# Moving the weighted sum of gathered expert rows from VectorE to GpSimd, with a second copy of `merged`

**Profile.** How to read it: one execution, slowest core, us unless ns; L and a number is a source line. 1 busy time by engine, 2 the same in 40 slices (tenths; PEclk the granted TensorE clock), 3 DMA queues, 4 the chain that set the end, 5 groups by cost and what they waited for, 6 DMA issues and landing times.

```text
span 14572.8 us, 84997 instructions
## 1 busy us (share of the span) xinstructions
PE 5827.2 (40%) x22424; PEld 2418.2 (17%) x22424; DVE 7946.3 (55%) x23864; ACT 2374.1 (16%) x2909; POOL 8237.2 (57%) x8225
## 2 busy tenths in 40 slices
PE   6766722746225612756225612756225610010000
PEld 2313111221111201231111201231111200000000
DVE  4454975435756793435756793435756792056001
ACT  2222401213112301213112301213112300000000
POOL 0000047770477756771477756771477756777776
PEclk6776755567566755577666655677666755555555
DMA  2022002121012001212012001212012000001000
GB/s 38 15 30 40 1 9 41 20 35 24 13 22 47 15 11 25 38 33 28 13 22 47 15 11 28 35 34 26 13 22 47 15 11 16 13 16 19 13 13 15
DMA packets 611342, 337.68 MB, mean 23 GB/s; under 512 B 348580, under 2 KB 560884, under 8 KB 610676
## 3 DMA queue, kind: packets, MB, share of 16 engines
q1 hardware_dynamic: 348712, 197.50, 7.9%
q0 software_dynamic: 262144, 134.74, 6.4%
HBM read 283.21 MB, written 48.43 MB: 23 GB/s over the span
## 4 chain that ended last, share of the span: by engine, by line
POOL 37%; DVE 25%; PE 18%; issue 13%; DMA 4%; SPq 2%; ACT 2%; ACTq 0%; DVEq 0%; POOLq 0%
POOL got L174 37%; PE ps L1266 3%; PE ps L1231 3%; DVE ps L1377 3%; DVE ps L1353 3%; DVE a_part L1356 2%; PE ps L1251 2%; DVE a_rd L1386 1%; DMA qk_parts<-a_parts 1%; PE ps L1283 1%; DMA v_rows<-a_qf 1%; DVE merged L192 1%; PE ps L558 1%; SPq L1049 1%; DVE p_hot L1528 1%
## 5 line engine op out<-in xcount | busy, mean ns | idle before, releaser
L174 POOL DMA_INDIRECT got<-in_L_ffn_expert_v,expert x8192 | 8232.1, 1005 | 6305.4 <-DVE expert L1571 3404.0
L1231 PE MATMUL ps<-a_ka,a_qa 96*128 96x512 bf16 (+3 forms) x2816 | 1329.0, 498 | 1499.8 <-SPq L133 744.8
L1318 ACT ACTIVATE a_ex<-ps 128x1024 f32<-128x1024 f32 (+3 forms) x1408 | 1337.0, 965 | 2666.9 <-DVE ps L1377 1049.7
L189 DVE TENSOR_TENSOR got<-got,wt 128x1024 f32<-128x1024 f32 x256 | 314.0, 1226 | 2637.2 <-DMA got<-in_L_ffn_expert_v,expert 2614.9
L1356 DVE TENSOR_REDUCE a_part<-ps 128x1 f32<-128x512 f32 (+3 forms) x1792 | 1060.6, 630 | 587.9 <-PE ps L1231 297.7
L1637 PE MATMUL ps<-ident,merged 128*128 128x128 f32 x128 | 34.6, 381 | 3098.6 <-DVE merged L192 1861.7
L1251 PE MATMUL ps<-a_qa,a_ka 99*128 99x512 bf16 (+3 forms) x2816 | 1052.1, 453 | 178.7 <-ACT a_ex L1318 112.0
L1266 PE MATMUL ps<-a_ex,a_va 128*32 128x512 f32 (+3 forms) x5632 | 922.0, 736 | 8.7 <-ACT a_ex L1318 8.7
L320 PE MATMUL ps<-ident,ln_y 128*128 128x128 f32 x584 | 134.6, 421 | 1724.2 <-DVE ln_y L312 1724.2
L1377 DVE SCALAR_TENSOR_TENSOR ps<-yT,a_al,ps 128x512 f32<-128x512 f32 x1024 | 713.0, 750 | 78.7 <-PE ps L1251 76.5
L1231 PEld LDWEIGHTS ps<-a_ka,a_qa 96*128 96x128 bf16 x2816 | 281.6, 105 | 2756.1 <-DVE a_part L1353 951.4
(11 more groups left out here) (322 smaller groups left out, 10377.0 us busy)
## 6 DMA issues: line engine op xcount, KB each, us to landing
got<-in_L_ffn_expert_v,expert POOLq DMA_INDIRECT x8192
qk_parts<-a_parts SPq DMA_DIRECT2D x32, 768.0 KB, 14.3
a_qa<-qk_parts SPq DMA_DIRECT2D x96, 256.0 KB, 13.7
a_ka<-qk_parts SPq DMA_DIRECT2D x96, 256.0 KB, 15.3
qk_parts<-a_parts SPq DMA_DIRECT2D x128, 96.0 KB, 3.6
a_qa<-qk_parts SPq DMA_DIRECT2D x24, 512.0 KB, 28.3
a_ka<-qk_parts SPq DMA_DIRECT2D x24, 512.0 KB, 32.4
e_w<-in_L_ffn_W SPq DMA_DIRECT2D x64, 128.0 KB
```

Of the source, the lines that this page charges most:

```text
L174: pool.indirect_dma_start(self.got[slot][:, j, :], None, self.a["L3_ffn_expert_v"], bass.IndirectOffsetOnAxis(self.expert[:, i, col:col + ...
L189: dve.tensor_tensor(rows, rows, self.wt[:, i, hs, :].rearrange("p h k -> p (h k)").unsqueeze(2) .broadcast_to([P, RG, HD]), ALU.mult).then ...
L1231: last = pe.matmul(bank[:, 0:width], qa[0:KT, h, qt * P:(qt + 1) * P], ka[0:KT, h, ch * HALF:ch * HALF + width], start=True, stop=True)
L1318: act.activation(ex[:, 2 * (n // 2 % 2) + pair, :, 0:width], ps[:, 2 * (n % 2):2 * (n % 2) + 2, 0:width], ACT.Exp, scale=0.25).then_inc(s[ ...
```

**Timings so far.**

| | before |
|---|---|
| time, median of 3 runs | 14586.42 us (14576.81 to 14590.27) |
| the profiled execution's own time / its span | 14574.52 us / 14572.8 us |
| TensorE busy | 5827.2 us (40%) |
| VectorE busy | 7946.3 us (55%) |
| ScalarE busy | 2374.1 us (16%) |
| GpSimd busy | 8237.2 us (57%), 8225 instructions |
| chain that ended last | POOL 37%, DVE 25%, PE 18%, issue 13%, DMA 4% |

**Computes.**

```python
h = (x @ W_in.T).reshape(B, T, H, HD)                       # H = 8 heads, HD = 32
scores_a = jnp.einsum('bthd,hsd->bths', h, keys_a)          # 128 scores each
scores_b = jnp.einsum('bthd,hsd->bths', h, keys_b)
top_a_s, top_a_i = jax.lax.top_k(scores_a, K)               # K = 16
top_b_s, top_b_i = jax.lax.top_k(scores_b, K)
...
top_scores, top_pos = jax.lax.top_k(prod_s_flat, K)         # 16 of the 256 sums
top_expert_idx = jnp.take_along_axis(prod_i_flat, top_pos, axis=-1)
top_weights = jax.nn.softmax(top_scores, axis=-1)
sel_v = expert_v[top_expert_idx]                            # 16 rows of 32 floats per head
activation = jax.nn.sigmoid(jnp.einsum('bthd,d->bth', h, u_shared))[..., None]
weighted_v = jnp.einsum('bthk,bthkd->bthd', top_weights, sel_v)
merged = (activation * weighted_v).reshape(B, T, Dm)
proj = merged @ W_out.T                                     # then a layer norm over proj
```

**Modification.** GpSimd now does the weighing too. After the gathers of group n it waits for those of group n - 1 and for the tile's weights, multiplies the 32 rows by their weights, halves them by three additions within the slot (16 rows of each head to 8, 4, 2), and adds the last two into `merged`. VectorE weighs nothing, and the table of assumed times that placed its weighing is gone. `merged` has a copy for even and one for odd layers. There are 3 slots of gathered rows in place of 5.

```diff
-SLOTS = 5
+SLOTS = 3
...
-        self.merged = sb("merged", [P, T, D])
+        self.merged = sb("merged", [P, 2, T, D])
...
-    def weigh(self, dve):
...
-        dve.tensor_tensor(rows, rows, self.wt[:, i, hs, :].rearrange("p h k -> p (h k)").unsqueeze(2)
-                          .broadcast_to([P, RG, HD]), ALU.mult).then_inc(s["rows_weighed"], 1)
-        dve.wait_ge(s["rows_weighed"], self.weighed)
-        dve.tensor_reduce(self.merged[:, t, HD * HG * part:HD * HG * (part + 1)].rearrange("p (h d) -> p h d", d=HD),
-                          rows.rearrange("p (h k) d -> p h d k", k=KP), AX.X, ALU.add).then_inc(s["rows_used"], 1)
...
+    def weigh(self, pool, n):
+
+        s, slot = self.sem, n % SLOTS
+        i, part = n // GPT, n % GPT
+        layer, t = i // T, i % T
+        rows = self.got[slot][:, :, :]
+        byhead = rows.rearrange("p (h k) d -> p h k d", k=KP)
+        if part == 0:
+            pool.wait_ge(s["weights_done"], i + 1)
+        pool.wait_ge(s[f"gathered{slot}"], 16 * RG * (n // SLOTS + 1))
+        pool.tensor_tensor(rows, rows, self.wt[:, i % RING, HG * part:HG * part + HG, :].rearrange("p h k -> p (h k)").unsqueeze(2)
+                           .broadcast_to([P, RG, HD]), ALU.mult).then_inc(s["rows_summed"], 1)
+        self.sums += 1
+        for k in (8, 4, 2):
+            pool.wait_ge(s["rows_summed"], self.sums)
+            pool.tensor_tensor(byhead[:, :, 0:k, :], byhead[:, :, 0:k, :], byhead[:, :, k:2 * k, :],
+                               ALU.add).then_inc(s["rows_summed"], 1)
+            self.sums += 1
+        pool.wait_ge(s["rows_summed"], self.sums)
+        if t == 0 and part == 0 and layer >= 2:
+            pool.wait_ge(s["layers_read"], self.read_after[layer - 2])
+        d0 = HD * HG * part
+        pool.tensor_tensor(self.merged[:, layer % 2, t, d0:d0 + HD * HG].rearrange("p (h d) -> p h d", d=HD),
+                           byhead[:, :, 0, :], byhead[:, :, 1, :], ALU.add).then_inc(s["rows_used"], 1)
...
-            for n in range(GPT * tiles0, GPT * (tiles0 + N)):
+            g0, g1 = GPT * tiles0, GPT * (tiles0 + N)
+            for n in range(g0, g1):
                 k.gather(pool, n)
+                if n > g0:
+                    k.weigh(pool, n - 1)
+            k.weigh(pool, g1 - 1)
...
             for i in range(N):
-                while k.weighed < GPT * (tiles0 + i - RING + 1):
-                    k.weigh(dve)
                 choose(i)
...
-            while k.weighed < GPT * (T * layer + q1):
-                k.weigh(dve)
             dve.wait_ge(s["results_ready"], N)
```

More of the change, by code:

```diff
@@ L53 @@
         "table_ready", "v_scored", "weights_ready")
-FLIGHT = ("indices_ready", "gathered0", "gathered1", "gathered2", "gathered3", "gathered4", "rows_weighed", "rows_used",
-          "stage_done", "stage_open", "loaded")
-SLOTS = 5
+FLIGHT = ("indices_ready", "weights_done", "gathered0", "gathered1", "gathered2", "rows_summed", "rows_used",
+          "layers_read", "stage_done", "stage_open", "loaded")
+SLOTS = 3
 HG = 2
@@ L62 @@
 RING = 2 * T
[L63 to L66, removed]
 class Core:
@@ L113, in open @@
         self.loads = 0
[L114 to L117, removed]
+        self.chosen = self.sums = self.finishes = 0
+        self.read_after = {}
     def unique(self, name):
@@ L1340, in _ @@
                 for e in plan:
-                    k.pass_time(dve, PLAN_US[variant] / len(plan))
                     if e[0] == "max":
@@ L1578, in choose @@
                 link(dve.reciprocal(zt[:, 3, :], zt[:, 2, :]))
-                link(dve.tensor_tensor(wt, wt, zt[:, 3, :].unsqueeze(2).broadcast_to([P, HP, KP]), ALU.mult))
+                dve.tensor_tensor(wt, wt, zt[:, 3, :].unsqueeze(2).broadcast_to([P, HP, KP]),
+                                  ALU.mult).then_inc(s["weights_done"], 1)
+                dve.wait_ge(s["weights_done"], tiles0 + i + 1)
                 dve.sem_inc(s["weights_ready"], 1)
-            k.clock += 25.0
             for i in range(N):
-                while k.weighed < GPT * (tiles0 + i - RING + 1):
-                    k.weigh(dve)
                 choose(i)
-                k.clock += 35.0
-                k.sent()
-                k.pass_time(dve, 4.0)
     k.loads = k.loading(NL)
@@ L1637, in _ @@
                     last = pe.transpose(ps[:, t % 4, c * P:(c + 1) * P],
-                                        k.merged[:, t, c * P:(c + 1) * P], k.ident[:, :])
+                                        k.merged[:, layer % 2, t, c * P:(c + 1) * P], k.ident[:, :])
                 last.then_inc(s["transposed"], 1)
@@ L1682, in _ @@
             dve.scalar_tensor_tensor(out=xv, in0=pv.rearrange("p t n -> p (t n)"), scalar=0.5, in1=xv,
-                                     op0=ALU.mult, op1=ALU.add)
-            k.allowed = GPT * (T * (layer + 1) + q1)
-            k.pass_time(dve, 25.0)
+                                     op0=ALU.mult, op1=ALU.add).then_inc(s["layers_read"], 1)
+            k.finishes += 1
+            k.read_after[layer] = k.finishes
     k.loads = k.loading(3)
@@ L1706, in layout @@
     return r
-EARLY = ((coupling_ffn, 85.0), (lambda k: attention(k, 0), 92.0), (coupling_ffn, 85.0), (expert_ffn, 93.0),
-         (lambda k: attention(k, 1), 138.0))
-LATE = ((expert_ffn, 93.0), (lora_ffn, 58.0), (lambda k: attention(k, 2), 88.0), (lora_ffn, 58.0))
+EARLY = (coupling_ffn, lambda k: attention(k, 0), coupling_ffn, expert_ffn, lambda k: attention(k, 1))
+LATE = (expert_ffn, lora_ffn, lambda k: attention(k, 2), lora_ffn)
 AHEAD = 6
 def layers(k, stages):
[L1717 to L1721, removed]
+    for stage in stages:
         stage(k)
```

**Outcome.** Faster: a run takes 3.4% less time than it did.

| | before | after |
|---|---|---|
| median | 14588.42 us (14576.81 to 14603.27, 8 runs) | 14095.4 us (14089.19 to 14120.14, 8 runs) |
| ratio | | 0.9664, 95% interval 0.9653 to 0.9674 |
| span of the profiled execution | 14572.8 us | 14065.6 us |
| VectorE busy | 7946.3 us | 7314.7 us |
| GpSimd busy | 8237.2 us (57%) | 9421.3 us (67%) |

A forecast was written before the change was run, and what follows sets the result against it. GpSimd was taken to bound the kernel nearly from end to end: 1972 us start + 10725 gathers with gaps + 1382 passes + 120 remaining idleness = 14200 us, range 13980 to 14620.

The forecast's parts named there:

- GpSimd's account closes over the whole kernel: Kernel before: GpSimd's start, gathers, issue gaps, index waits and slot waits make 14537 us of the 14573 us span.
- The five GpSimd passes: GpSimd's added weighing, 1984 elements a group: estimated 5.4 us a group, 1382 us in all, on the engine setting the end.
- The gathers were priced unchanged at 10725 us: GpSimd's gathers with issue gaps over 256 groups: entered in the forecast sum as 10725 us.
- the sum's miss: Whole kernel: the forecast sum was 1972 + 10725 + 1382 + 120 = 14200 us.
- Idleness of GpSimd: GpSimd's waits for indices and slots after its start: 1840 us forecast to shrink to about 120 us.
- all 408 us of slot waits: GpSimd's waits for slots VectorE had not freed: the second `merged` was to end all 408 us.
- The relief of VectorE: VectorE, freed of weighing and fixed waits: 400 to 500 us a two-layer cycle, six tenths on the path, indices just in time.
- 430 us of waiting for indices in a cycle: GpSimd in a two-layer cycle before the change: some 430 us of about 3270 us is waiting for indices.
- The other side: Passes at 8 us a group, from mutual waits and shared SBUF reads: GpSimd alone needs 14850 us; chance of slower 0.18.
- three slots in place of five cost nothing: Slots of gathered rows: cutting five to three costs nothing, as only two are in use at a time.

**Why the prediction was right.**

The prediction named 14200 us in a range of 13980 to 14620 us and faster; measured is 14095.4 us.

**What sets the time.** The claim was that GpSimd's account closes over the whole kernel. It does: after the change 1958.6 us before the first gather, 104 us of idleness, 10634 us of gathers with their gaps and 1339 us of weighing, 14035 us of a span of 14066 us. The cycle below is that of two layers, of which the kernel has four: a quarter of GpSimd's gathers, gaps and weighing, plus its idleness in one cycle.

**The price.** The five GpSimd passes were put at 5.4 us a group, 1382 us; they took 5.23 us, 1339 us, and all of it stood on the engine that sets the end. When all passes but the last small addition were left out, some 1230 us, the kernel ran in 13238.7 us, 857 us less: the rest came back as waits for indices. The gathers were priced unchanged at 10725 us and took 92 us less, 69 us of it in the gathers themselves; this is over half of the sum's miss against 14035 us. VectorE's weighing had slowed them: with it left out of the kernel before they fell from 8232.1 to 8120.5 us, and with it put beside GpSimd's weighing they rose from 8156.2 to 8247.7 us. The forecast left out the 31 us behind GpSimd's last pass (14035 to 14066 us), and the median lies another 30 us above the profiled span; both worked the other way.

**The gain, and the main cause.** Idleness of GpSimd was forecast to fall from 1840 to 120 us and fell to 104 us. The main cause is that VectorE no longer stands still for gathers at places that a table of assumed times had fixed in its program, 299 us of each cycle. Standing there it delayed the choosing of the indices for which GpSimd then idled. VectorE's weighing work, 198 us a cycle, is the smaller part of the same delay. Three measurements show it:

- Before the change, with VectorE's work left out and its waits kept: GpSimd still idled 1665 us of 1840 us. Of 182 us of work taken out of a cycle 84 us came back as longer waits, and the cycle shrank by 81 us, from 3277 to 3196 us.
- With GpSimd weighing, one copy of `merged`, and VectorE running its two weighing instructions on a tile of its own, so that its work is back and its waits are not: no idleness for indices in the steady cycle, which took at most 3048 us, 229 us less than before the change. The kernel took 14442.2 us, because GpSimd also carries its own weighing.
- With VectorE weighing and room for two more tiles in `merged`, later times in the table took the kernel from 14220.7 to 13940.2 us: VectorE's waits ahead of the last stretch fell from 554 to 237 us, its work was the same, and GpSimd's idleness behind its start fell from 1434 to 1128 us.

**The second copy of `merged`.** The prediction credited it with all 408 us of slot waits. In the changed kernel it is worth only 70 us (14165.2 us without it); room for two more tiles in the kernel before gave 363 us (14220.7 us). There the slot waits acted through VectorE as well: one of 137 us made the following groups land late against the table, and VectorE waited 138 us more in that stretch. Of the 299 us that it waited in a cycle, 144 us went with the slot waits. The two remedies overlap, and a sum that credits each alone counts the same time twice.

**A step that was mis-sized.** The relief of VectorE, 400 to 500 us a cycle, was taken to lie on the path for six tenths, and so to bring indices just in time. With the change made but four of the five GpSimd passes left out, GpSimd waits for the other engines again, and their cycle shows as 2815 us against 3277 us: 462 us of 497 us (198 us of work, 299 us of waits), more than nine tenths. Part of the 462 us could be the second copy's; but against the kernel with VectorE weighing and room for two more tiles (3154 us), which has no slot waits either, it is 339 us of 353 us (198 and 155), as large a share. The prediction also read 430 us of waiting for indices in a cycle, where the rows give 427.5 + 33.1 = 461 us. The likely reason is that in the choosing of experts VectorE is nearly always busy (195.5 of 200 us from 5300 to 5500 us in the kernel before), and that its waits stop every engine that feeds on it; no run separates this by stage. The surplus bought nothing: GpSimd needs 2993 us a cycle and has 178 us in hand, which is why the sum was right in spite of it.

**The other side.** 8 us a group was named as the way to be slower. Sharing with VectorE was seen, but small: even with VectorE's weighing beside it, the passes rose from 1245.6 to 1300.2 us in sum, 0.2 us a group. That three slots in place of five cost nothing held: GpSimd waited 1.4 us for one.

The change is not the only way to the gain, nor the one that gains most here: with the work kept on VectorE, room for two more tiles and the later table (13940.2 us) the kernel is 155 us faster than with the change. GpSimd, the engine that sets the end, then carries no passes, though it still idles 1128 us behind its start. What the table's best values are was not tried.

**What to carry to other kernels.**

When one engine's account closes over the whole span, split its time into work and idleness, and follow each idle stretch to what the releasing engine was doing: here it was itself waiting, in program order, for the first engine's own transfers. Work placed by assumed times in an in-order stream turns each delay of a transfer into a stop of everything behind it; place it later (the later table was worth 280 us here), or put it on the engine that issues the transfers, and pay its price there. Moving work onto the engine that sets the end pays only as far as its idleness goes (here 1736 us against 1339 us), so try the cheaper cure of that idleness first.

**What the runs showed of the hardware.**

- GpSimd's additions follow a straight line. Between 12500 and 14000 us, where VectorE is mostly idle, the passes of the changed kernel took (busy us, mean ns):

```profile
L182 POOL TENSOR_TENSOR got<-got,wt 128x1024 f32<-128x1024 f32 x33 | 63.3, 1919 | 0.6
L187 POOL TENSOR_TENSOR got<-got 128x512 f32<-128x512 f32 x33 | 41.6, 1260 | 2.6
L187 POOL TENSOR_TENSOR got<-got 128x256 f32<-128x256 f32 x33 | 23.8, 722 | 2.6
L187 POOL TENSOR_TENSOR got<-got 128x128 f32<-128x128 f32 x33 | 14.9, 453 | 2.6
L194 POOL TENSOR_TENSOR merged<-got 128x64 f32<-128x64 f32 x33 | 10.5, 318 | 2.6
```

  From 318 to 1260 ns for 64 to 512 elements it is 2.1 ns an element and some 185 ns besides. The multiplication, with its broadcast second operand, is cheaper than that line (1919 ns where it would give 2335 ns), and 1.57 times VectorE's 1226 ns; whether by the operation or by the broadcast no run separates. The Trainium skill, GPSIMD Engine Reference, section 3.1, gives about 2.6 cycles an element for a two-input operation, an estimate of 2.2 ns at the 1.2 GHz of the page, and 1.96 times VectorE's time for an addition of 2048 elements. The additions here agree: the slope is 2.1 ns, and the line carried on to 2048 elements gives 4.49 us, an estimate, 1.96 times the 2.29 us that VectorE's two-input instruction of that size takes in the kernel before. The broadcast multiplication does not agree.
- VectorE's weighing costs GpSimd time although the two work on different groups: about 0.4 us a group in the gathers (112 us of 256 groups, and 91 us the other way round), and 0.2 us in the passes. The trace shows which of its two instructions does it (kernel before; start, duration, both in us):

```profile
12505.45 0.94 POOL L174 DMA_INDIRECT got<-in_L_ffn_expert_v,expert  x1 [0.30 <-issue]
12506.61 1.23 DVE L189 TENSOR_TENSOR got<-got,wt 128x1024 f32<-128x1024 f32 x1 [37.84 <-DMA got<-in_L_ffn_expert_v,expert]
12506.69 1.97 POOL L174 DMA_INDIRECT got<-in_L_ffn_expert_v,expert  x1 [0.30 <-issue]
12507.87 1.87 DVE L192 TENSOR_REDUCE merged<-got 128x64 f32<-128x1024 f32 x1
12508.96 0.94 POOL L174 DMA_INDIRECT got<-in_L_ffn_expert_v,expert  x1 [0.30 <-issue]
```

  The gather that starts during the multiplication, which reads two operands, ends 0.82 us after it; the one that starts during the sum, which reads one, takes its usual 0.94 us. So it is over the whole kernel: of 243 gathers that start during such a sum none takes over 1 us. VectorE's other two-operand multiplications, in the choosing of experts, hold gathers up in the same way (2.02 us beside `p_hot<-p_hot,p_rise`), so the sum of the gathers also moves with what else of VectorE they run beside. The Trainium skill, SBUF — State Buffer, section SBUF: two separate sides, says that a VectorE instruction with two SBUF inputs contends with a GpSimd instruction that reads SBUF. The passes' 55 us and the held gathers fit that.
